# Attention with a routed expert layer: values first in the opening, variance first in the tail, and idle products before the expert tiles

**Profiler page.** The page is one execution under the profiler, slowest core; times in us unless marked ns, Lnnn a source line. Parts: engine busy times, 40 slices in busy tenths (PEclk is TensorE's granted clock), DMA queues, the critical chain, the costliest instruction groups (busy, mean ns, idle before and its releaser), DMA issues.

```text
span 307.4 us, 7376 instructions
## 1 busy us (share of the span) xinstructions
PE 275.1 (89%) x2784; PEld 230.1 (75%) x2784; DVE 231.0 (75%) x575; ACT 228.8 (74%) x429; POOL 106.2 (35%) x140
## 2 busy tenths in 40 slices
PE   7889899999999999999999999989788159999970
PEld 7658677878878778878787878868576159999960
DVE  1789976775778999777899877788866614798880
ACT  4499787788797788889778888896735317888860
POOL 6033211322132433434334242453252500555462
PEclk9999999999999999999999999999999758999995
DMA  6869999990000000000000000000010163566500
GB/s 185 230 185 346 299 248 266 260 217 0 2 3 0 2 0 3 11 20 9 2 0 2 2 20 9 11 0 2 3 35 2 35 193 130 195 201 214 184 29 1
DMA packets 31718, 27.35 MB, mean 89 GB/s; under 512 B 1771, under 2 KB 25270, under 8 KB 31684
## 3 DMA queue, kind: packets, MB, share of 16 engines
q1 hardware_dynamic: 29828, 24.48, 29.8%
q0 software_dynamic: 1248, 2.14, 2.2%
q10 hardware_dynamic: 608, 0.28, 0.4%
HBM read 9.46 MB, written 11.78 MB: 69 GB/s over the span
## 4 chain that ended last, share of the span: by engine, by line
PE 71%; DVE 13%; ACT 7%; issue 4%; POOL 2%; DMA 1%; POOLq 0%; DVEq 0%; ACTq 0%
PE ps_work L996 8%; PE ps_scores L1246 7%; PE ps_scores L1050 7%; PE ps_work L997 6%; PE ps_work L998 6%; PE ps_scores L1044 5%; PE ps_work L991 4%; PE ps_ctx L1079 4%; PE ps_ctx L1081 3%; PE ps_ctx L1080 3%; PE ps_scores L1257 3%; PE ps_proj L1257 3%; DVE p_lo L675 2%; PE ps_work L1032 2%; PE ps_proj L996 2%
## 5 line engine op out<-in xcount | busy, mean ns | idle before, releaser
L416 POOL TENSOR_SCALAR_AFFINE_SELECT probs<-probs 128x512 f32<-128x512 f32 x64 | 47.4, 762 | 132.3 <-ACT probs L493 132.2
L493 ACT ACTIVATE probs<-ps_scores,log_factor 128x1024 f32<-128x1024 f32 x64 | 54.2, 900 | 15.6 <-PE ps_scores L1044 15.4
L675 DVE TENSOR_TENSOR p_lo<-probs,p_hi 128x1024 f16<-128x1024 f32 x64 | 58.7, 959 | 3.5 <-ACT p_hi L500 3.4
L500 ACT CAST p_hi<-probs 128x1024 f16<-128x1024 f32 x64 | 50.2, 837 | 0.2 <-POOL probs L416 0.2
L1050 PE MATMUL ps_scores<-w2T 64*128 64x256 f32 x256 | 50.2, 389 | 0.0
L1044 PEld LDWEIGHTS ps_scores<-w2T 64*128 64x128 f32 x256 | 35.5, 186 | 13.1 <-issue 11.6
L1079 PEld LDWEIGHTS ps_ctx<-v_hi,p_hi 128*128 128x128 f16 x384 | 34.7, 98 | 12.3 <-issue 7.9
L478 ACT ACTIVATE w2T<-ps_work,small 128x512 f32<-128x512 f32 x64 | 40.8, 694 | 2.5 <-PE ps_work L998 2.4
L1044 PE MATMUL ps_scores<-w2T 64*128 64x128 f32 x256 | 42.0, 284 | 0.0
L1079 PE MATMUL ps_ctx<-v_hi,p_hi 128*128 128x65 f16 x384 | 38.4, 195 | 3.2 <-DVE p_lo L675 1.7
L596 ACT ACTIVATE w2n<-ps_scores,w1n 128x128 f32<-128x128 f32 x92 | 26.3, 369 | 17.0 <-PE ps_scores L1246 16.9
(11 more groups left out here) (183 smaller groups left out, 642.6 us busy)
## 6 DMA issues: line engine op xcount, KB each, us to landing
slots<-fill SPq DMA_DIRECT2D x4, 2244.0 KB, 22.5
w1n<-wb SPq DMA_DIRECT2D x23, 259.0 KB
w2n<-in_L_ffn_w_dram SPq DMA_DIRECT2D x1, 2048.0 KB, 15.1
w2n<-slots SPq DMA_DIRECT2D x19, 66.0 KB, 2.3
x_all<-in_L_attn_states_dram SPq DMA_DIRECT2D x1, 768.0 KB, 8.3
wb<-in_L_attn_Wq_dram SPq DMA_DIRECT2D x2, 256.0 KB, 3.9
wb<-in_L_attn_Wk_dram SPq DMA_DIRECT2D x2, 256.0 KB, 4.2
wb<-in_L_attn_Wv_dram SPq DMA_DIRECT2D x2, 256.0 KB, 4.3
```

The source lines that it names most:

```text
L416: pool.affine_select(out=v, in_=v, compare_op=ALU.is_ge, fill=0.0, base=0, pattern=[[0, 4], [1, P]], channel_multiplier=-1).then_inc(probs ...
L493: act.activation(probs[:, g % 2, cols], ps[:, cols], ACT.Exp, scale=DH ** -0.5, bias=log_factor[:]).then_inc(exp_done, 1)
L500: act.copy(p_hi[:, g % 2, cols], probs[:, g % 2, cols]).then_inc(p_hi_ready, 1)
L675: dve.tensor_tensor(p_lo[:, g % 2, cols], probs[:, g % 2, cols], p_hi[:, g % 2, cols], ALU.subtract).then_inc(probs_ready, 1)
```

**Old kernel.**

| what | before |
|---|---|
| median of 3 runs | 307.81 us (307.74 to 307.96) |
| the profiled execution's own time | 310.56 us |
| its span | 307.4 us |
| PE (TensorE) busy | 275.1 us, 89% |
| DVE (VectorE) busy | 231.0 us, 75% |
| ACT (ScalarE) busy | 228.8 us, 74% |
| POOL (GpSimd) busy | 106.2 us, 35% |
| mean granted TensorE clock | 0.966 of full |

**Computes.**

```python
# x: (8, 256, 128); 16 heads of 64; 8 experts with F = 512
q, k, v = (tanh(x @ W + b) split into heads for Wq, Wk, Wv)
alpha = softmax(causal(q @ k.T / sqrt(64)))
ctx = (alpha @ v) merged to (8, 256, 1024)
x = layernorm(x + tanh(ctx @ Wo + bo))
aff = x @ cen.T                       # one expert per row
e = argmax(aff); a = sigmoid(aff[e])
h = layernorm(x) * ln_g[e] + ln_b[e]
y = x + relu(h @ w1[e].T + b1[e]) @ w2[e].T + b2[e]
x = layernorm(x + a * y + (1 - a) * x)
```

**Change tried.** In the opening the value units 0 to 3 all come ahead of the queries and keys of group 1 in the bank order. Units 2 and 3 are projected right after scores(0). The copy of the value bias, two copies of 512 on VectorE before, becomes one copy of 1024 on ScalarE. The splits of the second weight halves and of the output weights move one group later. yT gets two buffers and its first sum moves from the seventh group of a block to the second. In the tail the third block's placing moves from group 30 to behind the last normalisation, the last block's statistics and moments stand ahead of its affinities and choice, and TensorE gets twelve products of the identity with itself, whose result nobody reads, released behind GpSimd's third scatter of the last block.

```diff
 def value_units(k):
     if k < 0:
-        return (0, 1)
+        return (0, 1, 2, 3)
     if k < 5:
-        return ((2, 3), (4,), (5,), (6,), (7, 8))[k]
+        return ((), (4,), (5,), (6,), (7, 8))[k]
     return (k + 4,)
...
-    plan = [("q", 0), ("k", 0)] + [("v", m) for m in value_units(-1)]
+    plan = [("q", 0), ("k", 0)] + [("v", m) for m in value_units(-1)] + [("q", 1), ("k", 1)]
     for k in range(groups):
-        if k + 1 < groups:
+        if 1 <= k < groups - 1:
             plan += [("q", k + 1), ("k", k + 1)]
...
+KEEP_WARM_ROWS = 12
...  GpSimd
-                if i == 6:
+                if i == (6 if s == 0 else 1):
                     sum_xT(s)
...
             root(BLOCKS - 1)
             for t in range(BLOCK_TILES):
                 scatter(BLOCKS - 1, t)
+                if t == 2:
+                    pool.nop().then_inc(scatter_begun, 1)
...  ScalarE
             high_weights(2, 0)
+            act.wait_ge(bv_cleared, 1)
+            act.wait_ge(bv_loaded, 16)
+            act.copy(bv_parts[0:1, :], bv_row[:]).then_inc(bv_hi_ready, 1)
             act.wait_ge(small_ready, 1)
             tanh_qk(0)
             act.wait_ge(consts_ready, 2)
-            for m in value_units(-1):
+            for m in (0, 1):
                 tanh_v(m)
-            high_weights(2, 1)
-            act.wait_ge(small_turned, 2)
-            act.copy(small[:, 2 * C:SMALL], ps_ctx[:, 1, 2 * C:SMALL]).then_inc(small_ready, 1)
-            act.wait_ge(small_ready, 2)
...
                 exp_scores(k)
+                if k == 0:
+                    for m in (2, 3):
+                        tanh_v(m)
+                    high_probs(0)
                 if k + 1 < GROUPS:
                     tanh_qk(k + 1)
-                if k == 1:
+                if k == 0:
+                    high_weights(2, 1)
+                    act.wait_ge(small_turned, 2)
+                    act.copy(small[:, 2 * C:SMALL], ps_ctx[:, 1, 2 * C:SMALL]).then_inc(small_ready, 1)
+                    act.wait_ge(small_ready, 2)
+                if k == 2:
                     act.wait_ge(wout_loaded, 16)
                     act.copy(w_hi[3][:], stage[:, 3 * HD:4 * HD]).then_inc(wout_hi_ready, 1)
...
-                if k == 0:
+                if k == 1:
                     high_weights(0, 1)
                     high_weights(1, 1)
...  VectorE
-                link(dve.tensor_copy(bv_parts[0:1, cols], bv_row[:, cols]))
...
-            dve.wait_ge(bv_cleared, 1)
-            dve.wait_ge(bv_loaded, 16)
+            low_weights(2, 0)
+            dve.wait_ge(bv_hi_ready, 1)
             split_bv(0)
-            low_weights(2, 0)
...
-                if s >= 1 and i == (6 if s == BLOCKS - 1 else 7):
+                if 1 <= s < BLOCKS - 1 and i == 7:
                     place(s - 1)
                     place_slots(s - 1)
             low_ctx(GROUPS - 2)
             normalise(GROUPS - 1)
+            place(BLOCKS - 2)
+            place_slots(BLOCKS - 2)
             low_ctx(GROUPS - 1)
...
             last_residual()
+            link(stats_of(range(BLOCK_TILES)))
+            moments()
             take_aff(BLOCKS - 1)
             choose(BLOCKS - 1)
-            link(stats_of(range(BLOCK_TILES)))
-            moments()
             take_ranks(BLOCKS - 1)
...  TensorE
             project_qk(0)
-            for m in value_units(-1):
+            for m in (0, 1):
                 project_v(m)
...
                 scores(k)
+                if k == 0:
+                    for m in (2, 3):
+                        project_v(m)
                 if k + 1 < GROUPS:
                     project_qk(k + 1)
...
             for n in range(9, 16):
                 turn_weights(n)
+            pe.wait_ge(scatter_begun, 1)
+            for n in range(KEEP_WARM_ROWS):
+                pe.matmul(ps_ctx[:, 0, 0:P], ident[:], ident[:], start=True, stop=True)
```

More of the change, by code:

```diff
@@ L154, in attention_moe @@
         pay = sb("pay", [P, BLOCK_TILES, ROW])
-        yT = sb("yT", [P, BLOCK])
+        yT = sb("yT", [P, 2, BLOCK])
         cenT = sb("cenT", [P, E])
@@ L230, in attention_moe @@
         wv_split = sem("wv_split")
+        bv_hi_ready = sem("bv_hi_ready")
         bv_split = sem("bv_split")
@@ L424, in sum_xT @@
             def sum_xT(b):
-                wait(pool, aff_taken, b)
+                wait(pool, aff_taken, b - 1)
                 pool.wait_ge(xT_split, 2 * (b + 1))
-                pool.tensor_tensor(yT[:], xT_hi[:, b % 2, :].bitcast(F32), xT_lo[:, b % 2, :].bitcast(F32),
+                pool.tensor_tensor(yT[:, b % 2, :], xT_hi[:, b % 2, :].bitcast(F32), xT_lo[:, b % 2, :].bitcast(F32),
                                    ALU.add).then_inc(xsum_ready, 1)
@@ L434, in add_attn @@
                 pool.wait_ge(proj_drained, b + 1)
-                pool.tensor_tensor(yT[:], yT[:], aT[:], ALU.add).then_inc(yT_ready, 1)
+                pool.tensor_tensor(yT[:, b % 2, :], yT[:, b % 2, :], aT[:], ALU.add).then_inc(yT_ready, 1)
             def scatter(b, t):
@@ L555, in _ @@
                     high_ctx(k - 2)
-                if k < GROUPS - 1:
+                if 1 <= k < GROUPS - 1:
                     high_probs(k)
@@ L822, in _ @@
             low_weights(1, 0)
-            dve.wait_ge(bv_cleared, 1)
-            dve.wait_ge(bv_loaded, 16)
+            low_weights(2, 0)
+            dve.wait_ge(bv_hi_ready, 1)
             split_bv(0)
-            low_weights(2, 0)
-            for m in value_units(-1):
+            dve.memset(seen[:], 0.0).then_inc(seen_ready, 1)
+            for m in (0, 1):
                 split_v(m)
             split_bv(1)
[L830 to L833, removed]
+            for m in (2, 3):
+                split_v(m)
             def drain_beside(k):
@@ L863, in _ @@
                 if k == 0:
+                    low_weights(2, 1)
+                    dve.wait_ge(small_ready, 2)
+                    dve.tensor_copy(cenT[:], small[:, CEN:CEN + E])
+                if k == 1:
                     low_weights(0, 1)
                     low_weights(1, 1)
-                if k == 1:
+                if k == 2:
                     dve.wait_ge(wout_hi_ready, 1)
@@ L886, in _ @@
             dve.wait_ge(proj_drained, BLOCKS)
-            dve.tensor_tensor(yT[:], yT[:], aT[:], ALU.add).then_inc(yT_ready, 1)
+            dve.tensor_tensor(yT[:, (BLOCKS - 1) % 2, :], yT[:, (BLOCKS - 1) % 2, :], aT[:], ALU.add).then_inc(yT_ready, 1)
             last_residual()
+            link(stats_of(range(BLOCK_TILES)))
+            moments()
             take_aff(BLOCKS - 1)
             choose(BLOCKS - 1)
-            link(stats_of(range(BLOCK_TILES)))
-            moments()
             take_ranks(BLOCKS - 1)
@@ L1125, in write_beside @@
                     pe.wait_ge(yT_ready, blk + 1)
-                    return affinities(beside_aff)
+                    return affinities(blk, beside_aff)
                 pe.wait_ge(chosen_ready, blk + 1)
@@ L1129, in write_beside, with affinities @@
                 return ranks(beside_rank)
-            def affinities(o):
+            def affinities(blk, o):
                 for t in range(BLOCK_TILES):
-                    last = pe.matmul(o[:, t * E:(t + 1) * E], yT[:, t * P:(t + 1) * P], cenT[:], start=True, stop=True)
+                    last = pe.matmul(o[:, t * E:(t + 1) * E], yT[:, blk % 2, t * P:(t + 1) * P], cenT[:], start=True, stop=True)
                 return last
@@ L1156, in last_affinities @@
                 b = fill_work("aff", blk)
-                affinities(ps_work[:, b, 0:BLOCK_TILES * E]).then_inc(work_filled[b], 1)
+                affinities(blk, ps_work[:, b, 0:BLOCK_TILES * E]).then_inc(work_filled[b], 1)
             def last_ranks(blk):
```

**After the run.** The edit hardly moved the run time (-0.45%).

The kernel after the change takes 306.80 us (median of 6 runs, 306.40 to 307.63), beside 308.19 us for the kernel before on the same chips (6 runs, 307.74 to 309.49). The ratio is 0.9955, with a 95% interval of 0.994 to 0.997. That is 1.4 us less; 1.9 us were forecast, and the time lies inside the stated range.

The account below looks back on a forecast made before the run. Bounds: ScalarE and VectorE in the opening, a serial VectorE chain to GpSimd's root and the scatter in the tail, then TensorE, at first at half clock. 307.8 - 0.3 - 0.5 - 1.1 = 305.9 us, range 304.1 to 307.5.

Parts of the forecast that it names:

- The placing: Tail: moving the third block's rows behind the last normalisation delays the last low part by about what it frees; zero.
- Variance ahead of the choice: Tail: statistics before affinities put the choice into the shadow of GpSimd's 1.68 us root; -0.5 us.
- The clock's 1.1 us: Expert tiles: idle products and an earlier start bring the return of TensorE's full clock forward; -1.1 us.
- The opening: Opening: bias copies leave VectorE and scores precede a weight cast, saving a third of VectorE's idle 0.97 us; -0.3 us.

**Why the forecast of 305.9 us held, and why most of its steps did not.**

**The main cause was a term that the forecast did not have.** GpSimd's sum of the transposed rows (1.27 us) ran beside VectorE's choice of expert and held its last operation for 0.98 us in place of 0.19 us, on the path that sets the end. The change moves that sum five groups earlier in three of the four blocks. With the sum put back alone, the operation took 0.98 us again and the ratio to the kernel before went from 0.9955 to 0.9989, which is 1.0 us. Together with the third block's placing it is the whole result: these two parts alone, in the kernel before, gave 0.9938 (0.9916 to 0.9960), 306.59 us beside 308.53. The forecast mentions neither the sum nor its second buffer, and so gave them no price. By the Trainium skill (SBUF — State Buffer, "Who interferes with whom" and "Summary: rules for kernel authors") a VectorE instruction with two operands in SBUF contends with a GpSimd instruction that reads SBUF, and the second one to issue waits until the first has finished. The traces agree: `chosen` has two such operands, began 0.33 us behind the sum and ended with it, and it took 0.19 us wherever the sum was away; `first`, with one operand, took 0.19 us beside the sum.

In the traces the last block's last normalisation of contexts starts 2.0 us earlier than before (224.52 against 226.50). Of this 0.8 us are the shorter `chosen` of the last block, 0.2 us the same in the blocks before (the kernel with the two parts alone is 0.19 us ahead at the normalisation in front of this choice, 209.63 against 209.82), 0.6 us the placing, and 0.4 us the opening (209.21 against 209.63 at the same step).

**The placing was called neutral and was worth about 0.6 us.** The reason given was that behind the last normalisation it delays the last low part by about as much as it frees. Of its 2.0 us in group 30 only 0.6 us were on the path: with it gone, VectorE waits 1.35 us there for the contexts that come next. And at its new place it runs in 1.3 us, inside the time in which VectorE waits for the transpose and ScalarE's cast (1.37 us idle there before), and costs nothing. With the placing put back alone, the last normalisation started at 225.08 in place of 224.52, and the ratio rose from 0.9955 to 0.9992, which is 1.1 us; what lies beyond the 0.6 us is open.

**Variance ahead of the choice was to bring 0.5 us and brought nothing that can be measured.** The forecast put the choice of expert into the time in which GpSimd takes the root (1.68 us). With the old order put back alone, the kernel takes 306.88 us, ratio 0.9939, which is not slower than the change. The mechanism forecast did occur: the statistics no longer wait for the choice, and the first scatter comes 12.8 us after the last normalisation rather than 13.9. The failed step is that nothing else would move. The choice now comes later, TensorE waits 1.84 us for it in place of 0.67 us, its clock halves near 235.2, and it is at half clock for most of the remaining weight transposes: 28 passes take 4.92 us, where 20 took 2.52. This fall came in all five kernels profiled with this order, between 233.4 and 235.2 us, and in none of the three with choice first before the transposes were done. In four of the five VectorE then waited 0.5 to 0.9 us for the gate's exponential, which ScalarE took only behind its copies of those transposes, and the scatter came 13.2 to 13.6 us after the last normalisation. And in all five the first rows needed 2.98 to 3.68 us to land, in the three with the old order 2.22 to 2.26 us. From the last normalisation to the first tile:

| order of the last block | us, each profiled kernel |
|---|---|
| choice first | 22.47, 22.46, 22.52 |
| variance first | 22.64, 23.25, 23.63, 22.97, 23.30 |

**The clock's 1.1 us were put down to the wrong thing.** The forecast said that the idle products and an earlier start would bring the clock's return forward. With the products taken away the ratio was 0.9969 (0.9947 to 0.9991), against 0.9955 with them, and in that trace the clock came back 3.8 us after the first tile, sooner than with them (5.1 us). Twelve products end at 241.7 us, the rows land at 247.1, and the clock had fallen again by 246. The forecast did call them too short and too early, and then counted on them still. What it had nearly right is the size of the prize: with 32 products, nearly up to the first tile, the clock stayed whole through the tiles and the kernel took 304.94 us, by the ratios (0.9890 against 0.9955) 2.0 us less than with twelve. The forecast read a price of 2.7 to 3.4 us from the trace for 6.8 us at half clock, and the lower end is the better one: from the first tile's start to the start of the last row tile's normalisation it is 51.4 us with 6.8 us at half clock (before), 50.3 with 5.1 (after), and 48.8 with none, so 6.8 us cost 2.6 us.

**The opening was to bring 0.3 us. The traces show as much or more, not for the reason given, and the whole time doesn't show it.** The forecast took a third of VectorE's idle 0.97 us and called it the one idle stretch there. It was not: ahead of it the kernel before has 1.98 us, and the kernel after, in which the 0.97 us are gone, has two others. The kernel before, then the kernel after:

```profile
12.84 0.43 DVE L684 TENSOR_SCALAR v_hi<-w2T 128x512 f16<-128x512 f32 x1 [1.98 <-ACT w2T L486]
```

```profile
16.47 0.48 DVE L695 TENSOR_SCALAR v_hi<-w2T 128x512 f16<-128x512 f32 x1 [1.14 <-ACT w2T L490]
...
24.17 0.21 DVE L678 RECIPROCAL rden<-ps_ctx 128x8 f32<-128x8 f32 x1 [3.00 <-PE ps_ctx L1125]
```

The scores of group 3 still come 0.3 us earlier in the trace after (39.34 against 39.65 for the same part), and 0.3 to 1.0 us earlier in the six traces with the new opening than in the two with the old; by group 28 it is 0.4 us. In the whole time it can't be seen. The kernel with the choice ahead of the statistics differs from the one with the two parts alone by the new opening and the twelve products only, and their ratios are 0.9939 and 0.9938, each to within 0.3%. The opening was not timed alone.

So the sum of -1.9 us came near the measured -1.4 us because two gains that it did not count (the sum's 1.0 us and the placing's 0.6 us) stood in for two that did not come (0.5 us and 1.1 us). That the time came out near is luck.

**What to carry to other kernels.**

Before pricing a move by its own length, look at what runs beside it on GpSimd: here a sum of 1.27 us held a tiny two-operand VectorE operation until the sum ended (0.98 us in place of 0.19), and moved to a stretch where no such operation was on the path it cost nothing that these runs show. An operation moved off the path is worth only what the path still waits for at its old place, and it is free at its new place if VectorE waits there for another engine. Idle products on TensorE pay where they reach nearly up to the work that they are to keep fast (1.24 us ahead of it here), and not where they end 5.5 us ahead of it; and before an order is changed on VectorE, ask what TensorE then waits for, because the wait can halve its clock.

**What the runs showed of the hardware.**

- The time from the first tile to the return of the clock differed between kernels whose tiles are the same: 6.8, 5.1, 3.8, 6.4, 5.6, 3.7 and 5.8 us in seven traces, with no relation to the idle products. Executions of one kernel differed too: the mean granted clock of the kernel before was 0.965 to 0.975 of full, in spans of 305.6 to 307.2 us. The stretch from the first tile to the last row tile's normalisation follows it: 51.4, 50.3, 49.9, 51.0, 50.6, 49.9 and 50.7 us, and 48.8 us where the clock stayed whole.
- The 6.8 us at half clock cost 2.6 us (51.4 less 48.8). By the Trainium skill (TensorE: Matmul & The Clock Gate, "Terms") the penalty is about the throttled time multiplied by the missing share of the clock, an estimate of 3.4 us for 6.8 us at half. The measurement is lower. TensorE is not the only limit there; at full clock, in the kernel with 32 products, it was busy for 1.88 and 1.69 of 2 us in the windows from 248 and from 250.
- The first row loads took 2.98 to 3.68 us in five traces with variance first and 2.22 to 2.26 us in three with the choice first, though in all of them they were issued 1.2 to 1.3 us behind the first weight load. Why is open; it was not tried.
